# Graph attention with layer norm: the flag gathered earlier, rolled loops in a skipped branch, and the wait for the stores behind it

### Which function is being tuned?

```python
Wh = x @ W
Wh1 = Wh @ a[:128, :]
Wh2 = Wh @ a[128:, :]
e = leaky_relu(Wh1 + Wh2.T, 0.2)
attention = where(adj > 0, e, -9e15)
attention = softmax(attention, axis=1)
y = x + elu(attention @ Wh)
out = (y - mean(y)) / sqrt(var(y) + 1e-5)      # along the last axis
```

### What was edited?

Three things are edited.

1. On VectorE, `flags()` now stands ahead of `scaled(NB - 4)` rather than behind it, and the wait for TensorE's row with the reduction to `wide` now stands ahead of `weights(NB - 1)` rather than behind the last `scaled(NB - 1)`.
2. ScalarE waits for the output stores behind its branch, and no longer ahead of it. The semaphore `s_fin`, by which it told SyncE of them, is gone; inside the branch SyncE waits for the stores itself.
3. On the general path two loops of VectorE that Python wrote out 32 times (`for q in range(DJ)`) become loops of the hardware (`Fori`).

```diff
@@ SyncE, inside its branch
-                sp.wait_ge(s_fin, 1)
+                sp.wait_ge(s_out, 16 * (1 + NB - FOURS))
@@ ScalarE
             sqrt_var(NB - 1)
-            act.wait_ge(s_out, 16 * (1 + NB - FOURS))
-            act.sem_inc(s_fin, 1)
 
             act.wait_ge(s_flag, 1)
             with act.If(act.value_load(wide[0:1, 0:1]) > 0):
...
+
+            act.wait_ge(s_out, 16 * (1 + NB - FOURS))
@@ VectorE, the last batches
             weights(NB - 2)
             spreads(NB - 2)
             inverse(NB - 3)
+            flags()
             scaled(NB - 4)
-            flags()
             inverse(NB - 2)
             joined(NB - 3)
+            dve.wait_ge(s_ft, 1)
+            nc.vector.tensor_reduce(wide[:, :], psum[0:1, 2, 0:P], AX.X, ALU.max).then_inc(s_flag, 1)
             weights(NB - 1)
             spreads(NB - 1)
...
             scaled(NB - 1)
-            dve.wait_ge(s_ft, 1)
-            nc.vector.tensor_reduce(wide[:, :], psum[0:1, 2, 0:P], AX.X, ALU.max).then_inc(s_flag, 1)
@@ VectorE, inside its branch (the second loop likewise)
-                        for q in range(DJ):
+                        dve.sem_inc(c_passed, 1)
+                        with dve.Fori(0, DJ) as q:
                             k0 = ((g * DC + c) * DJ + q) * 3
-                            nc.vector.tensor_scalar(c_edge, adj_ring[:, 0, q, :], 0.0, 2 * FAR, ALU.is_gt,
-                                                    ALU.mult).then_inc(c_max, 1)
+                            nc.vector.tensor_scalar(c_edge, adj_ring[:, 0, bass.ds(q, 1), :].rearrange(
+                                "p o i -> p (o i)"), 0.0, 2 * FAR, ALU.is_gt, ALU.mult).then_inc(c_max, 1)
...
-                            op = nc.vector.tensor_tensor(c_high, c_high, c_tedge, ALU.max)
-                            if q == DJ - 1:
-                                op.then_inc(c_seen, 1)
-                                dve.sem_inc(c_max, 1)
-                                dve.wait_ge(c_seen, (g * 2) * DC + c + 1)
-                            else:
-                                op.then_inc(c_max, 1)
-                                dve.wait_ge(c_max, k0 + 3)
+                            nc.vector.tensor_tensor(c_high, c_high, c_tedge, ALU.max).then_inc(c_max, 1)
+                            dve.wait_ge(c_max, k0 + 3)
+                            dve.sem_inc(c_passed, 1)
+                        dve.sem_inc(c_seen, 1)
```

More of the change, by code:

```diff
@@ L240, in gat_norm @@
         s_out = sem("s_out")
-        s_fin = sem("s_fin")
         s_ft = sem("s_ft")
@@ L968, in _ @@
                             dve.wait_ge(c_p, k + 1)
-                            nc.vector.scalar_tensor_tensor(out=c_wgt, in0=adj_ring[:, 0, q, :], scalar=0.0, in1=c_prob,
-                                                           op0=ALU.is_gt, op1=ALU.mult).then_inc(c_w, 1)
+                            nc.vector.scalar_tensor_tensor(out=c_wgt, in0=adj_ring[:, 0, bass.ds(q, 1), :].rearrange(
+                                "p o i -> p (o i)"), scalar=0.0, in1=c_prob, op0=ALU.is_gt,
+                                                           op1=ALU.mult).then_inc(c_w, 1)
                             dve.wait_ge(c_mm, k + 1)
```

### Where does the old version spend its time?

How to read it: one execution, slowest core, us unless ns; L and a number is a source line. 1 busy time by engine, 2 the same in 40 slices (tenths; PEclk the granted TensorE clock), 3 DMA queues, 4 the chain that set the end, 5 groups by cost and what they waited for, 6 DMA issues and landing times.

```text
span 769.8 us, 16416 instructions
## 1 busy us (share of the span) xinstructions
PE 371.5 (48%) x6364; PEld 324.6 (42%) x6364; DVE 443.9 (58%) x1774; ACT 590.1 (77%) x485; POOL 416.8 (54%) x403
## 2 busy tenths in 40 slices
PE   5942322637264463726355272725445372675532
PEld 4821212627153352726245271724435261565432
DVE  4584317373563837455472826457373775778884
ACT  2895667786968788797977879797887969689933
POOL 1010576637275674727476473727557377765571
PEclk9955555656556565655656565565657575675655
DMA  8999999999999999999999999999999999999920
GB/s 344 426 389 430 419 405 410 405 420 405 416 408 409 415 404 417 404 416 407 407 412 403 413 406 415 403 404 411 400 405 403 409 404 398 406 379 410 419 83 26
DMA packets 34289, 299.57 MB, mean 389 GB/s; under 512 B 9243, under 2 KB 11307, under 8 KB 17057
## 3 DMA queue, kind: packets, MB, share of 16 engines
q1 hardware_dynamic: 21312, 276.97, 87.8%
q0 software_dynamic: 12896, 21.54, 8.0%
HBM read 298.32 MB, written 8.45 MB: 399 GB/s over the span
## 4 chain that ended last, share of the span: by engine, by line
DMA 62%; ACT 21%; issue 7%; DVE 5%; PE 5%; ACTq 0%; DVEq 0%
DMA adj_ring<-adj_t 62%; ACT mask_ring L431 14%; PE psum L1093 2%; ACT agg L441 2%; ACT L440 2%; ACT expd L440 1%; PE psum L1047 1%; ACT x_turn L456 1%; PE psum L1034 1%; DVE vals L745 1%; ACT L448 1%; DVE pack_tmp L530 0%; PE psum L1062 0%; PE psum L1096 0%; DVE pack_sum L533 0%
## 5 line engine op out<-in xcount | busy, mean ns | idle before, releaser
L431 ACT ACTIVATE mask_ring<-adj_ring,half 128x2048 bf16<-128x2048 int32 x256 | 498.4, 1999 | 137.6 <-DMA adj_ring<-adj_t 135.7
L403 POOL DMA_INDIRECT vals<-table,nbr_i x320 | 345.4, 1079 | 268.0 <-DVE nbr_i L645 147.5
L1062 PE MATMUL psum<-pack,mask_ring 128*128 128x8 bf16 x4096 | 146.3, 168 | 356.9 <-ACT mask_ring L431 356.9
L1062 PEld LDWEIGHTS psum<-pack,mask_ring 128*128 128x128 bf16 x4096 | 129.4, 103 | 396.2 <-ACT mask_ring L431 389.2
L1093 PE MATMUL psum<-vals,ident 128*128 128x129 f32 x640 | 128.9, 372 | 3.6 <-DVE vals L745 3.6
L1093 PEld LDWEIGHTS psum<-vals,ident 128*128 128x128 f32 x640 | 116.5, 276 | 3.8 <-DVE vals L745 3.8
L591 DVE MAX8 word<-psum 128x8 f32<-128x512 f32 x64 | 44.7, 698 | 115.9 <-PE psum L1062 115.9
L409 POOL DMA_INDIRECT vals<-table,over_i x64 | 65.7, 1027 | 19.5 <-issue 19.5
L766 DVE TENSOR_SCALAR den<-psum 128x4 f32<-128x4 f32 (+2 forms) x20 | 3.1, 155 | 85.6 <-PE psum L1096 85.6
L745 DVE TENSOR_TENSOR vals<-vals,wgt 128x2580 f32<-128x2580 f32 (+2 forms) x20 | 46.4, 2318 | 0.7
L596 DVE MAX8 word<-left 128x8 f32<-128x512 f32 x64 | 44.5, 695 | 2.2
(11 more groups left out here) (130 smaller groups left out, 480.4 us busy)
## 6 DMA issues: line engine op xcount, KB each, us to landing
adj_ring<-adj_t SPq DMA_DIRECT2D x127, 2048.0 KB, 18.1
vals<-table,nbr_i POOLq DMA_INDIRECT x320
table<-vals POOLq DMA_DIRECT2D x4, 1040.0 KB, 20.6
x_all<-x SPq DMA_DIRECT2D x8, 512.0 KB, 6.7
out<-x_all SPq DMA_DIRECT2D x1, 3328.0 KB
adj_ring<-adj_t SPq DMA_DIRECT2D x2, 1024.0 KB, 17.3
vals<-table,over_i POOLq DMA_INDIRECT x64, 6.7
out<-x_all SPq DMA_DIRECT2D x5, 128.0 KB
```

The source lines that it names most:

```text
L403: nc.gpsimd.indirect_dma_start(out=found[:, k, t, s, :], out_offset=None, in_=table, in_offset=bass.IndirectOffsetOnAxis(ap=nbr_i[:, k, t, ...
L431: nc.scalar.activation(mask_ring[:, n % RM].rearrange("p q i -> p (q i)"), adj_ring[:, m % RA, n % DS * CJ:(n % DS + 1) * CJ].rearrange("p ...
L1062: op = nc.tensor.matmul(psum[:, it % 4, at:at + WJ], mask_ring[:, n % RM, q, :], pack[:, :], start=False, stop=True, skip_group_check=True)
```

### How long did it take before?

| what | us |
|---|---|
| time, median of 3 (range) | 771.66 (769.77 to 772.17) |
| the profiled execution, its own time | 771.82 |
| its span in the trace | 769.8 |
| DMA transfers of `adj_t`, share of the chain that ended last | 62% |
| busy: ACT, DVE, POOL, PE | 590.1, 443.9, 416.8, 371.5 |

### What did the forecast say?

The adjacency stream was taken to bound the kernel up to its tail; 0.2 - 0.5 = -0.3 us if ScalarE is last, 0.2 - 2.6 = -2.4 us if VectorE's second fetch is; forecast 770.7 us, between them, range 768.6 to 772.1.

### Did it help?

The kernel now needs 0.62% less time.

| | before | after |
|---|---|---|
| time, median of 6 (range), us | 771.13 (769.77 to 772.17) | 766.52 (765.31 to 766.80) |
| ratio (95% interval) | | 0.9938 (0.9926 to 0.9949) |
| the profiled execution's own time, us | 771.82 | 766.39 |
| its span, us | 769.8 | 764.3 |
| end of the last norm in its trace, us | 762.67 | 762.37 |

The kernel became 4.6 us faster. In these two traces the last norm ends 0.3 us apart, so the gain lies behind it, where 7.1 us became 2.0 us.

What follows compares the result with a forecast made beforehand.

Steps and rivals of the forecast that it cites:

- within 0.3%: Outcome class for the whole kernel's time, given chance 0.59, against 0.36 for faster and 0.05 for slower.
- First, ScalarE: Behind the last norm: ScalarE's flag load after the stores sets the end; about 0.5 us saved; held a little likelier.
- Second, VectorE: Behind the last norm: VectorE's jump over unrolled loops, with instruction fetches, sets the end; up to 2.6 us saved.
- Third, the fixed end of the program: Behind the last norm, up to the end at 769.8 us: a fixed stretch that no edit changes.
- The cost of the early flag: Up to the last norm: the reduction to `wide` ahead of the last weighting delays everything behind it by 0.2 us.
- VectorE's jump: At 763.5 us, over the unrolled loops: may wait for fetches until 767; a rolled body saves up to 2.6 us.
- The second block: 8 KB instruction fetch at about 767.0 us: if needed, VectorE is last until 767; it may be mere read-ahead.
- The prediction's 2.6 us: Most that the rolled body saves in the tail: VectorE last until 767, against about 764.4 for ScalarE without its load.
- ScalarE's later wait: Behind the last norm: with the wait behind the branch, the 464 ns flag load hides under the store, saving about 0.5 us.
- The way to slower: The flag's reduction waits for TensorE's row, delaying the last weighting by a further microsecond or two, to 774.0 us.

### Why was the prediction wrong?

The prediction gave 770.7 us, 1.0 us below the 771.66 us then known, with a range of 768.6 to 772.1, and held "within 0.3%" the likeliest. The measured time was 766.52 us against 771.13 us before (now the median of six), faster by 0.6%.

**The main cause, which the prediction did not name.** All five engines load a flag and branch before they may finish. Each then closes its queue with a DRAIN, and the program ends when the last of them is through; GpSimd's DRAIN takes 5.95 us, the others' mostly under 0.05 us. Before the change the flag was reduced behind the last norm, at 762.9 us, so the DRAIN ran from 763.6 to 769.5 us and the kernel ended at 769.8. With the flag reduced ahead of the last weighting, the same DRAIN of 5.95 us runs from 755.7 to 761.7 us, under the last norms, and the kernel ends 2.0 us behind the last norm rather than 7.1. The early flag alone, with the loops written out and ScalarE's wait in its old place, took 766.88 us. The other two parts without it took 771.35 us, ratio 1.0006 (0.9996 to 1.0016). With the flag late but GpSimd freed of its wait and branch the time was 767.69 us. And with nothing changed but a second DRAIN put on GpSimd right behind its last gather, the closing one took 41 ns and the time was 768.61 us, against 770.84 us for the kernel before beside it.

**The step that failed** was the list of what could set the end: "First, ScalarE", "Second, VectorE", "Third, the fixed end of the program, which no edit touches". GpSimd was not on it. Neither engine of the list was last: ScalarE arrived at 765.0 us and VectorE at 766.3, and GpSimd was through at 769.5. The DRAIN was in the trace of the kernel before, in the queue's rows for the line that closes the block, but such instructions of the queue are in neither the busy times nor the timeline. The 5 us between the last branch (764.8) and the end (769.8) looked empty, and an empty stretch was taken for a fixed one or for VectorE's. So the early flag, which brought nearly the whole gain, was entered in the sum only as a cost of 0.2 us.

**The cost of the early flag** was sized rightly: the path from the reciprocal of batch `NB-3` to the end of the last norm grew from 11.14 to 11.36 us. The first part of it, to the start of the last weighting, is 4.06 us in all four traces with the late flag and 4.29 to 4.31 us in all four with the early one. The rest of it hangs on TensorE's granted clock when the last batch's ten matmuls start: 7.07 us where it was 0.5, as in the traces before and after, and 6.81 us in the other three traces with the early flag, where it was 1.0. There the clock gave the 0.2 us back.

**VectorE's jump** was a real delay, but hidden. With the two loop bodies written out 32 times VectorE reached its closing DRAIN 2.9 us behind its branch; with them rolled up, 0.2 us. The Trainium skill (Runtime: NRT & Kernel Launch, section Instruction fetch mechanics) says that a taken branch to a target outside the window of fetched instructions must wait for a fetch; this case agrees in kind: with the loops written out one 8 KB block of instructions moved within the 2.9 us (before the change from 764.5 to 765.0 us), and with them rolled up none did. The second block, which the prediction thought might be needed or "mere read-ahead", moved at 766.9 us, behind VectorE's arrival at 766.3, so it was not waited for. The prediction's 2.6 us comes close to the 2.7 us measured, but by luck, since it was counted up to that second block. Before the change the delay ended 3.1 us ahead of GpSimd, so removing it alone gave nothing. With the flag early VectorE does become last if the loops are written out: the stretch behind the last norm is then 3.5 us rather than 2.0 us, while the medians differ by only 0.4 us (766.90 against 766.52).

**ScalarE's later wait** was sized rightly at about 0.5 us for its own arrival, and was no gain either while GpSimd came later. Put back into the changed kernel, ScalarE's old order took 766.30 us, and the stretch behind the last norm grew by 0.5 us in the trace: a difference that the time cannot show.

**The way to slower**, a stall of VectorE for TensorE's row, did not come: the row was ready at 752.6 us, and the reduction followed the operation before it at 754.76 us without a gap.

### What carries over to other kernels?

When the span goes on for microseconds behind the last busy instruction, list what each engine's queue does there, semaphores, branches and DRAINs included, and note which engine arrives last; only what moves that arrival moves the time, and the next in line bounds the gain. A flag on which all engines branch should be known as early as the data allows, because everything that an engine must do to finish is held behind it. After gathers by GpSimd, let it drain where others still work: one added DRAIN behind the last gather brought 2.2 us here (768.61 us against 770.84 us for the kernel before on the same chip), where the whole change brought 4.6.

### What did the runs show of the hardware?

GpSimd's DRAIN took 5953 ns in every trace in which it started after the gathers were done, whether 3.2 us behind the end of the last of them (kernel after) or 10.6 us (kernel before), so the time does not run off by itself while GpSimd waits. Issued while gathers were running, it ended 5.96 us behind the last one, in both kernels where it did. A second DRAIN took 41 ns. So, as far as this one pair shows, the price is paid once for what went before, and not for each DRAIN. The start of the program bears this out: there, ahead of all gathers and behind a few MEMSETs, GpSimd executes a DRAIN too (view of line 1217 of the kernel before), and it took 188 ns.

```profile
L1217 POOLq DRAIN  x1: 188/188/188, 0.4 to 0.4; - x1
```

That it is the gathers that cost the 5.95 us, and not other work of GpSimd in between, is likely but not shown: no kernel without gathers was run, and what the price consists of stays open.

The Trainium skill (VectorE: DVE Perf Modes, section The DRAIN you can't avoid) calls the DRAINs that the runtime adds at a kernel's start and end a constant of about 12 ns on all five engines. The closing DRAINs here are another kind, put down to a line of the kernel, so that figure should not be carried over to them. On SyncE, ScalarE and VectorE they are near it, 7 to 41 ns. TensorE's took 8 ns where its work was done and 863 to 1715 ns where matmuls were still running, and GpSimd's took 5953 ns.
